# Softplus on ScalarE, filters read from PSUM and running counts kept, in the edge block of a graph-network kernel

## The chip, the cores and the metric

One core of one Trainium2 chip runs the kernel. The metric is the device time of one launch in microseconds, and the median of several runs is compared.

## What is computed

A message-passing layer on 10000 nodes and 10000 edges, followed by two layers of graph attention on the same edges. The change lies in the first layer's edge part. Cut to that, the reference is:

```python
s, v = hs[idx_j], hv[idx_j]                       # gathered rows of node messages, 4 x 32 numbers
ys, yv = Yr_ij[:, 0], Yr_ij[:, 1:4]
t_s1 = s * ys[:, None]
t_s2 = jnp.einsum('efc,ec->ef', v, yv) * IS3
t_v1 = s[:, :, None] * yv[:, None, :]
t_v2 = v * ys[:, None, None]
h = softplus(f_ij @ W1 + b1) - LOG2
Wf = ((h @ W2 + b2) * rcut_ij[:, None]).reshape(-1, F, 6)
edge = [t_s1 * Wf[..., 0], t_s2 * Wf[..., 1], t_v1 * Wf[..., 2:3], t_v2 * Wf[..., 3:4], ...]
agg = segment_sum(edge, idx_i)                    # F = 32
```

Only the first four filters reach the result. The attention layers want the edges in order of their target, so the kernel also sorts the edges by `dst` on the chip.

## The kernel before

The edges are 80 tiles of 125 (`TILES`, `PARTS`), in 20 groups of four (`GROUPS`, `GROUP`). The function `l0_edges` is one block: each of the five engines has its own instruction queue, everything is unrolled, and semaphores join the queues. Before it, a block makes the node messages; after it `l0_nodes` uses the sums. A barrier of all engines stands at either end of a block.

For each group `g` the edge work is this. SP loads `radial` and zeroes a part of the table `agg` that a later stage needs. TensorE makes the hidden sums (`hidden_of`, into `psH`). ScalarE takes Abs, Exp and Ln of them into `mag`; VectorE adds max(z, 0) and the constant (`half`, L511 and L514) to give `hidden`. TensorE multiplies that by the second weight (`filters`, into `psW`), VectorE multiplies `psW` by `rcut` into `filt` (L805), then forms the products of message, filter and `y` (`products`, L812 to L823). TensorE adds up rows of the same source in a tile (`sums`), ScalarE copies the sums out (`evacuate`, L753), and GpSimd adds each tile to the table in memory with an indirect DMA (`scatter`, L970). GpSimd also gathers the messages three groups ahead (`gather`, L959). A scatter waits until the scatter two tiles earlier has landed.

The sort is spread over the same groups. `COUNTED` and `RANKED` say how many groups' worth of sort work stands behind each edge group: counting behind groups 0 to 7 (two and three in turn), ranking behind 8 to 19 (two each, one at the end). Each destination is split into a row (of 80) and a column (of 125), and both are made into one-hots. Counting builds both (L843 and L848), counts earlier equal ones in the group, and adds up the one-hots' product over all groups in `psN`. Ranking builds the row one-hots once more, transposes them, looks up each edge's first rank in a table (`look_up`), and adds the group's counts to the table (L698 on TensorE, L879 on VectorE). From the rank come a row and column of the sorted order; VectorE builds 12 one-hots per group of four tiles (L903, L905; eight of them scaled by `src` or `dst`), and a matmul places the pair (`place`, L705).

The order on each engine is written out by hand. VectorE's is `products(g)`, `half(g + 2)`, then the counting or ranking steps. TensorE's is `hidden_of(g + 2)`, `filters(g + 1)`, `sums(g)`, sort steps. ScalarE's is the softplus of `g + 2`, `evacuate(g)`, and copies of the transposed one-hots. In the trace all buffers of the sort carry the name `xT`, since they are cut from that tile's space.

## Time and profile before

| | us |
|---|---|
| median of 3 runs | 3953.28 |
| lowest and highest | 3948.8, 3969.81 |
| the profiled execution | 3949.77 |
| its span, first to last instruction | 3948.0 |

Over the span TensorE is busy 2922.4 us (74%), VectorE 2041.9 (52%), ScalarE 1488.2 (38%) and GpSimd 1633.3 (41%). These shares average over many stages with different limits. The block of this case takes about a ninth of the span, between some 230 and 703 us, so its own windows and timelines have to be read. Start times are from the span's start. A row of the timeline gives start, duration, engine, line and operation, and in brackets the idle time of the engine ahead of it.

### The profile page before, as it was taken

To read this page: it belongs to the slowest core of one execution; us is meant where nothing else is said; L and a number is where in the kernel's file an instruction comes from. 1 tells how busy PE (TensorE), PEld (TensorE's weight loads), DVE (VectorE), ACT (ScalarE), POOL (GpSimd) and SP (SyncE) were. 2 spreads that over 40 slices of the span, in tenths; PEclk is the share of its full clock that TensorE was granted. 3 is DMA by queue.
4 is the path that set the end of the run, shared out by engine and by line. 5 is a ranking of instruction groups with operands and counts; after the bars stand their busy time and mean duration, and the time that the engine had idled before them with its cause. 6 is when DMAs were issued, how large, how long until landed. Compare 5 with 4: busy or idle time off the path is not lost. (4 is left out here: it accounts for less than half of the span.)

```text
span 3948.0 us, 58271 instructions
## 1 busy us (share of the span) xinstructions
PE 2922.4 (74%) x12770; PEld 2233.9 (57%) x12770; DVE 2041.9 (52%) x4156; ACT 1488.2 (38%) x2297; POOL 1633.3 (41%) x1341
## 2 busy tenths in 40 slices
PE   3636665577698997884897597989978839966933
PEld 2324554355476775663786555767756628854533
DVE  3637666465221223555564685432235556645978
ACT  3623321477343332332332622333423313335265
POOL 2337754111000445773785061004457728841611
PEclk8755676688799998997999798999989969987955
DMA  7845542677223224774444853223257734457567
GB/s 205 264 154 106 97 88 41 165 218 208 79 92 96 81 91 142 217 209 114 117 130 109 203 172 97 91 86 93 91 160 217 213 94 127 130 133 183 182 200 218
DMA packets 328993, 563.93 MB, mean 143 GB/s; under 512 B 164241, under 2 KB 175894, under 8 KB 311366
## 3 DMA queue, kind: packets, MB, share of 16 engines
q1 hardware_dynamic: 144728, 392.10, 33.7%
q0 software_dynamic: 183488, 165.52, 17.5%
q10 hardware_dynamic: 650, 5.00, 0.4%
q14 instruction: 93, 0.76, 0.1%
q8 instruction: 34, 0.56, 0.1%
HBM read 294.00 MB, written 282.70 MB: 146 GB/s over the span
## 5 line engine op out<-in xcount | busy, mean ns | idle before, releaser
L1544 PE MATMUL psP<-w_high,x_high 128*125 128x512 f32 x1920 | 779.5, 406 | 203.5 <-PEq L1540 201.4
L1544 PE MATMUL psP<-w_high,x_low 128*125 128x512 f32 x1920 | 767.4, 400 | 0.0
L1544 PE MATMUL psP<-w_low,x_high 128*125 128x512 f32 x1920 | 765.5, 399 | 0.0
L1496 DVE TENSOR_TENSOR x_low<-xT,x_high 128x1000 fp32r<-128x1000 f32 (+1 forms) x320 | 300.6, 940 | 737.6 <-DVEq L1494 737.5
L1454 ACT ACTIVATE row<-psP 125x512 f32<-125x512 f32 x480 | 287.4, 599 | 813.3 <-ACTq L1453 813.3
L1544 PEld LDWEIGHTS psP<-w_high,x_high 128*125 128x125 f32 x1920 | 361.8, 188 | 347.9 <-issue 263.2
L1488 POOL TENSOR_TENSOR row<-row,bias_row 125x512 f32<-125x512 f32 x160 | 206.7, 1292 | 784.8 <-POOLq L1487 784.8
L1544 PEld LDWEIGHTS psP<-w_high,x_low 128*125 128x125 f32 x1920 | 361.4, 188 | 92.9
L1544 PEld LDWEIGHTS psP<-w_low,x_high 128*125 128x125 f32 x1920 | 362.4, 189 | 85.2
L1444 ACT ACTIVATE x_high<-xT 128x1000 fp32r (+3 forms) x320 | 266.0, 833 | 162.1 <-ACTq L1439 136.4
L1736 POOL DMA_INDIRECT v_rows<-v,src_i x160 | 211.7, 1323 | 174.6 <-issue 154.8
L1868 PE MATMUL psY<-wo_high,a_high 128*125 128x512 f32 x640 | 266.7, 417 | 0.1
L1579 POOL DMA_INDIRECT q_rows<-q,dst_ext x160 | 213.6, 1335 | 123.9 <-issue 83.1
L1868 PE MATMUL psY<-wo_high,a_low 128*125 128x512 f32 x640 | 254.5, 398 | 0.0
L1868 PE MATMUL psY<-wo_low,a_high 128*125 128x512 f32 x640 | 253.7, 396 | 0.0
L1744 POOL DMA_INDIRECT agg<-y_rows,row_i x160 | 207.8, 1299 | 70.7 <-issue 46.2
L1579 POOL DMA_INDIRECT k_rows<-k,src_i x160 | 214.1, 1338 | 49.8 <-issue 46.7
L970 POOL DMA_INDIRECT agg_l<-summed,scat_i x80 | 162.4, 2031 | 168.2 <-issue 159.5
L1828 ACT ACTIVATE y_rows<-psY 125x512 f32<-125x512 f32 x160 | 95.8, 599 | 265.0 <-ACTq L1824 265.0
L1934 PE MATMUL psT_x<-ident,attn_rows 125*128 125x125 f32 x640 | 107.8, 342 | 112.9 <-PEq L1932 64.7
L1794 DVE TENSOR_TENSOR a_low<-psT_o,a_high 128x500 fp32r<-128x500 f32 x160 | 108.6, 679 | 158.6 <-DVEq L1793 158.6
L1589 DVE TENSOR_TENSOR q_rows<-q_rows,k_rows 125x512 f32<-125x512 f32 x160 | 111.1, 694 | 131.1 <-DMA k_rows<-k,src_i 130.4
(301 smaller groups left out, 5246.6 us busy)
## 6 DMA issues: line engine op xcount, KB each, us to landing
k<-row SPq DMA_DIRECT2D x160, 224.0 KB
q<-row SPq DMA_DIRECT2D x160, 224.0 KB
v<-row SPq DMA_DIRECT2D x160, 224.0 KB
attn_rows<-agg SPq DMA_DIRECT2D x40, 896.0 KB
x_rows<-x_rows SPq DMA_DIRECT2D x80, 448.0 KB
agg_l<-xT SPq DMA_DIRECT2D x40, 448.0 KB
agg<-xT SPq DMA_DIRECT2D x20, 896.0 KB
xin_d<-in_x SPq DMA_DIRECT2D x40, 448.0 KB
```

Of the source, the lines that this page charges most:

```text
L970: nc.gpsimd.indirect_dma_start(out=T.agg_l0[j % 2][:, :], out_offset=bass.IndirectOffsetOnAxis(ap=T.scat_i[:, tile:tile + 1], axis=0), in_ ...
L1444: nc.scalar.activation(x_high[:, b], xs, ACT.Copy).then_inc(s["high_done"], 1)
L1454: nc.scalar.activation(row[:, b], psP[n][0:PARTS], ACT.Copy).then_inc(adone, 1)
L1488: nc.gpsimd.tensor_tensor(row[:, b], row[:, b], bias_row[:], ALU.add).then_inc(row_ready[b], 1)
L1496: nc.vector.tensor_tensor(x_low[:, b], xs, x_high[:, b], ALU.subtract).then_inc(s["split_ready"], 1)
L1544: last = nc.tensor.matmul(psP[k % 4][0:PARTS], x[:, b, c, j * PARTS:(j + 1) * PARTS], w[:, c], start=n == 0, stop=n == len(parts) - 1)
L1579: nc.gpsimd.indirect_dma_start(out=rows[:, b], out_offset=None, in_=table[:, :], in_offset=bass.IndirectOffsetOnAxis(ap=index, axis=0), bo ...
L1589: nc.vector.tensor_tensor(q[:, b], q[:, b], k[:, b], ALU.mult).then_inc(done, 1)
L1736: nc.gpsimd.indirect_dma_start(out=v[:, n], out_offset=None, in_=T.v[:, :], in_offset=bass.IndirectOffsetOnAxis(ap=T.src_i[:, t:t + 1], ax ...
L1744: nc.gpsimd.indirect_dma_start(out=T.agg[:, :], out_offset=bass.IndirectOffsetOnAxis(ap=T.row_i[:, t:t + 1], axis=0), in_=y[:, n], in_offs ...
L1794: nc.vector.tensor_tensor(a_low[:, b], psT[b][:], a_high[:, b], ALU.subtract).then_inc(s["split_ready"], 1)
L1868: last = nc.tensor.matmul(psY[b][0:PARTS], a[:, b, c], w[:, c], start=k == 0, stop=k == len(parts) - 1)
```

## The change

Six things change, all in `l0_edges` but for one line ahead of it.

- The softplus is made by ScalarE alone. It takes Abs and Relu from the sums, then Exp, then Ln(0.5 x + 0.5), which holds the constant. The two addends are not added: `filters` multiplies both `hidden` and `mag` by the weight, in eight matmuls in place of four. Group 1 has a PSUM bank of its own for its sums.
- `rcut` is multiplied into `y` once, in the block before. `products` reads the filters from `psW` itself, and frees that bank only behind its last product.
- The row one-hots of all groups are kept from counting, and not built again.
- In counting, each group's running counts are copied out by ScalarE (`keep_counts`) and put back into `psN` by a matmul with the identity. The kept ones, with the first ranks added at once, are the tables for ranking, so the additions there fall away.
- In ranking, VectorE makes the row and the column one-hots of four tiles in one instruction each, and ScalarE makes the eight scaled copies (`pairs_of`). The look-ups have two banks.
- `COUNTED` and `RANKED` are new: counting two each behind groups 0 to 9, ranking behind 10 to 19.

```diff
+            nc.vector.tensor_tensor(T.y[:], T.y[:], bcast(T.rcut[:], 4), ALU.mult).then_inc(done, 1)
...
-    COUNTED = (2, 3, 2, 3, 2, 3, 2, 3) + (0,) * 12
-    RANKED = (0,) * 8 + (2, 2, 2, 2, 2, 2, 2, 2, 2, 2, 2, 1)
+    COUNTED = (2,) * 10 + (0,) * 10
+    RANKED = (0,) * 10 + (3, 2, 2, 2, 2, 2, 2, 2, 3, 3)
...
                 for j in range(GROUP):
-                    last = nc.tensor.matmul(psW[0:PARTS, j], hidden[:, g % 2, j * PARTS:(j + 1) * PARTS], W.w2[:, 0:4 * F],
-                                            start=True, stop=True)
+                    cols = slice(j * PARTS, (j + 1) * PARTS)
+                    nc.tensor.matmul(psW[0:PARTS, j], hidden[:, g % 2, cols], W.w2[:, 0:4 * F], start=True, stop=False)
+                    last = nc.tensor.matmul(psW[0:PARTS, j], mag[:, g % 2, cols], W.w2[0:F, 0:4 * F], start=False, stop=True)
...
+                if q > 0:
+                    nc.tensor.matmul(psN, T.ident[0:ROWS, 0:ROWS], counts[:, q - 1], start=True, stop=False)
                 for j in range(GROUP):
-                    add = nc.tensor.matmul(psN, in_row[:, q % 2, j], in_column[:, q * GROUP + j],
-                                           start=q == 0 and j == 0, stop=q == GROUPS - 1 and j == GROUP - 1)
+                    add = nc.tensor.matmul(psN, in_row[:, q, j], in_column[:, q * GROUP + j],
+                                           start=q == 0 and j == 0, stop=j == GROUP - 1)
...
-                pe.wait_ge(s["table_ready"], 1)
-                for j in range(GROUP):
-                    last = nc.tensor.matmul(psN, in_row[:, q % 2, j], in_column[:, q * GROUP + j], start=j == 0, stop=j == GROUP - 1)
-                last.then_inc(s["psU_ready"], 1)
...
             def softplus(g):
-                halves(act, None, g)[0]()
+                nc.scalar.activation(small, hidden_sums(g), ACT.Abs, bias=W.b1[:, 0:1]).then_inc(adone, 1)
+                nc.scalar.activation(hidden[0:F, g % 2], hidden_sums(g), ACT.Relu, bias=W.b1[:, 0:1]).then_inc(adone, 1)
...
+                nc.scalar.activation(small, small, ACT.Exp, scale=-1.0).then_inc(adone, 1)
...
+                nc.scalar.activation(small, small, ACT.Ln, bias=half[:, 0:1], scale=0.5).then_inc(s["hidden_ready"], 1)
...
+            def pairs_of(q):
+                for j in range(GROUP):
+                    tile = q * GROUP + j
+                    for k, value in ((0, T.src_f[:, tile:tile + 1]), (1, T.dst_f[:, tile + 1:tile + 2])):
+                        nc.scalar.activation(pair_hot[:, q % 2, j, k * TILES:(k + 1) * TILES], col_hot[:, q % 2, j], ACT.Copy,
+                                             scale=value).then_inc(adone, 1)
...
-                do(tt(filt[:].rearrange("p j k f -> p j (k f)"), psW[0:PARTS], bcast(rcut, 4 * F), ALU.mult))
-                dve.sem_inc(s["psW_free"], 1)
...
                 do(stt(out[:, :, 1], dot[:], 1.0 / math.sqrt(3.0), filt[:, :, 1], ALU.mult, ALU.mult))
+                dve.sem_inc(s["psW_free"], 1)
...
-                    hots.append(ts(row_hot[:, q % 2, j], iota, to_row[:, tile:tile + 1], None, ALU.is_equal))
-                    for k, value in ((0, T.src_f[:, tile:tile + 1]), (1, T.dst_f[:, tile + 1:tile + 2])):
-                        hots.append(ts(pair_hot[:, q % 2, j, k * TILES:(k + 1) * TILES], iota[:, 0:TILES], to_col[:, tile:tile + 1],
-                                       value, ALU.is_equal, ALU.mult))
+                do(tt(row_hot[:, q % 2], iota.unsqueeze(1).to_broadcast([PARTS, GROUP, PARTS]), bcast(to_row[:, tiles], PARTS), ALU.is_equal),
+                   tt(col_hot[:, q % 2], iota[:, 0:TILES].unsqueeze(1).to_broadcast([PARTS, GROUP, TILES]), bcast(to_col[:, tiles], TILES),
+                      ALU.is_equal))
...
-                if g + 2 < GROUPS:
-                    half(g + 2)
                 for q in of(COUNTED, g):
                     count_group(q)
```

VectorE before, in a ranking group, from the end of the softplus half to the first of the twelve one-hots (L893 to L897 turn ranks into rows and columns):

```order
L514 SCALAR_TENSOR_TENSOR hidden<-mag,hidden 32x500 [waits dve_done]
L843 TENSOR_TENSOR xT<-xT 125x320 [waits dve_done,in_row_free]
L879 TENSOR_TENSOR xT<-xT,psU 80x125 [waits dve_done,psU_ready]
L889 SCALAR_TENSOR_TENSOR xT<-psG,xT 125x125 [waits dve_done,psG_ready]
L889 SCALAR_TENSOR_TENSOR xT<-psG,xT 125x125 x3
L893 TENSOR_TENSOR xT<-xT 125x4 [waits dve_done]
L894 TENSOR_SCALAR xT<-xT 125x4 [waits dve_done]
L895 TENSOR_SCALAR xT<-xT 125x4 [waits dve_done]
L896 TENSOR_SCALAR xT<-xT 125x4 [waits dve_done]
L897 SCALAR_TENSOR_TENSOR xT<-xT 125x4 [waits dve_done]
L903 TENSOR_SCALAR xT<-xT 125x125 [waits dve_done,hot_free]
L905 TENSOR_SCALAR xT<-xT,src_f 125x80
```

VectorE now, from the last product of such a group to its two one-hots:

```order
L861 SCALAR_TENSOR_TENSOR edge<-dot,psW 125x4x32 [waits dve_done]
L918 SCALAR_TENSOR_TENSOR xT<-psG,xT 125x125 [waits dve_done,psG_ready]
L918 SCALAR_TENSOR_TENSOR xT<-psG,xT 125x125 x3
L922 TENSOR_TENSOR xT<-xT 125x4 [waits dve_done]
L923 TENSOR_SCALAR xT<-xT 125x4 [waits dve_done]
L924 TENSOR_SCALAR xT<-xT 125x4 [waits dve_done]
L925 TENSOR_SCALAR xT<-xT 125x4 [waits dve_done]
L926 SCALAR_TENSOR_TENSOR xT<-xT 125x4 [waits dve_done]
L929 TENSOR_TENSOR xT<-xT 125x500 [waits dve_done,hot_free]
L930 TENSOR_TENSOR xT<-xT 125x320
```

The softplus half, the row one-hots and the table step have gone; the twelve comparisons are two.

TensorE before, from the filters of the next group to the first placing:

```order
L651 MATMUL psW<-w_15,hidden 125x128 [waits hidden_ready,psW_free]
L651 MATMUL psW<-w_15,hidden 125x128 x3
L661 MATMUL psR<-edge,xT 125x256 [waits edge_ready,psR_free]
L661 MATMUL psR<-edge,xT 125x256 x3
L684 MATMUL psG<-xT 125x125 [waits row_T_ready,psG_free]
L684 MATMUL psG<-xT 125x125 x3
L692 MATMUL psT_s<-ident,xT 80x125 [waits in_row_ready]
L692 MATMUL psT_s<-ident,xT 80x125 x3
L698 MATMUL psU<-xT 80x125 [waits table_ready]
L698 MATMUL psU<-xT 80x125 x3
L705 MATMUL psP<-xT 125x160 [waits hot_ready]
L705 MATMUL psP<-xT 125x160 x3
```

TensorE now, at the same place:

```order
L661 MATMUL psW<-w_15,hidden 125x128
L662 MATMUL psW<-w_15,mag 125x128
L661 MATMUL psW<-w_15,hidden 125x128
L662 MATMUL psW<-w_15,mag 125x128
L671 MATMUL psR<-edge,xT 125x256 [waits edge_ready,psR_free]
L671 MATMUL psR<-edge,xT 125x256 x3
L702 MATMUL psG<-xT 125x125 [waits row_T_ready,psG_free]
L702 MATMUL psG<-xT 125x125 x3
L708 MATMUL psT_s<-ident,xT 80x125 x4
L715 MATMUL psP<-xT 125x160 [waits pair_ready]
L715 MATMUL psP<-xT 125x160 x3
```

The `mag` matmuls stand among the filters, the additions L698 have gone, and the placing waits for ScalarE instead of VectorE.

ScalarE before, a ranking group:

```order
L499 ACTIVATE mag<-psH,b_14 32x500 [waits psH_ready,mag_free]
L502 ACT_TABLE_LOAD [waits act_done]
L502 ACTIVATE mag<-mag 32x500
L505 ACT_TABLE_LOAD [waits act_done]
L505 ACTIVATE mag<-mag 32x500
L753 ACTIVATE summed<-psR 125x512 [waits psR_ready,summed_free]
L753 ACTIVATE summed<-psR 125x512
L769 ACTIVATE xT<-psT_s 80x500 [waits act_done,psT_ready]
L769 ACTIVATE xT<-psT_s 80x500 [waits psT_ready]
```

ScalarE now, the same with the first two of 16 scaled copies:

```order
L757 ACTIVATE mag<-psH,b_14 32x500 [waits act_done,psH_ready,hidden_free]
L758 ACTIVATE hidden<-psH,b_14 32x500
L762 ACT_TABLE_LOAD [waits act_done]
L762 ACTIVATE mag<-mag 32x500
L764 ACT_TABLE_LOAD [waits act_done]
L764 ACTIVATE mag<-mag,half 32x500
L773 ACTIVATE summed<-psR 125x512 [waits psR_ready,summed_free]
L773 ACTIVATE summed<-psR 125x512
L810 ACTIVATE xT<-psT_s 80x500 [waits act_done,psT_ready]
L791 ACTIVATE xT<-xT,src_f 125x80 [waits hot_ready]
L791 ACTIVATE xT<-xT,dst_f 125x80
```

The table loads are the same two; a Relu and the copies are new, and the next softplus stands behind a wait for VectorE's `hot_ready`.

## Rows read from the trace of the kernel before

**Rows 1.** Windows: length, then busy us (instructions) of PE, PEld, DVE, ACT, POOL; PEclk, DMA share, GB/s.
```profile
303.86:454.20 150.34, 100.73 (x347) 71.05 (x346) 107.51 (x314) 46.19 (x59) 110.36 (x64) 0.56 0.51 99
454.20:641.60 187.40, 123.82 (x558) 102.51 (x556) 128.47 (x488) 53.19 (x71) 107.19 (x64) 0.73 0.41 82
```

**Rows 2.** Timeline of GpSimd: first scatters of groups 0, 1, 9, 17, 19.
```profile
286.15 2.04 POOL L970 DMA_INDIRECT agg_l<-summed,scat_i  x1 [34.97 <-issue]
...
303.86 2.15 POOL L970 DMA_INDIRECT agg_l<-summed,scat_i  x1 [1.12 <-issue]
...
454.22 2.07 POOL L970 DMA_INDIRECT agg_l<-summed,scat_i  x1 [0.30 <-issue]
...
641.63 1.99 POOL L970 DMA_INDIRECT agg_l<-summed,scat_i  x1 [11.20 <-issue]
...
648.68 1.97 POOL L970 DMA_INDIRECT agg_l<-summed,scat_i  x1 [2.78 <-DMA agg_l<-summed,scat_i]
...
684.27 1.98 POOL L970 DMA_INDIRECT agg_l<-summed,scat_i  x1 [5.96 <-issue]
```

**Rows 3.** The scatter's line, issue to landing.
```profile
DMA to landing us min/median/max: 5.9/6.2/11.5
```

**Rows 4.** Timeline of ScalarE: a softplus, and the copying out of group 9.
```profile
278.02 0.67 ACT L499 ACTIVATE mag<-psH,b 32x500 f32<-32x500 f32 x1 [30.29 <-ACTq L498]
...
282.11 0.62 ACT L505 ACTIVATE mag<-mag 32x500 f32<-32x500 f32 x1
...
439.75 1.08 ACT L753 ACTIVATE summed<-psR 125x512 f32<-125x512 f32 x2 [0.90 <-ACTq L750]
```

**Rows 5.** Groups of ScalarE instructions by shape: busy, mean ns, idle before.
```profile
L1444 ACT ACTIVATE x_high<-xT 128x1000 fp32r x152 | 158.3, 1042 | 70.9 <-ACTq L1439 50.7 <-ACTq L1442 20.2
...
L1444 ACT ACTIVATE x_high<-xT 128x500 fp32r x152 | 94.9, 625 | 69.0 <-ACTq L1439 68.5 <-ACTq L1456 0.5
...
L1185 ACT ACTIVATE h_d<-xin_d,shift_d,rstd_d 125x512 f32<-125x512 f32 x80 | 62.4, 804 | 4.2 <-ACTq L1182 4.2
```

**Rows 6.** Timeline of TensorE: the block's start, then two ranking groups.
```profile
275.96 1.84 PE L643 MATMUL psH<-radial,w 20*32 20x500 f32 x2 [31.16 <-PEq L642]
277.73 2.07 PE L651 MATMUL psW<-w,hidden 33*125 33x128 f32 x8
279.73 3.78 PE L661 MATMUL psR<-edge,xT 125*125 125x256 f32 x8
286.21 1.93 PE L669 MATMUL psU<-xT 125*80 125x125 f32 x8 [2.71 <-PEq L667]
...
577.14 2.17 PE L705 MATMUL psP<-xT 125*125 125x160 f32 x8
...
590.19 1.11 PE L684 MATMUL psG<-xT 80*125 80x125 f32 x8 [1.63 <-PEq L682]
...
598.13 2.02 PE L684 MATMUL psG<-xT 80*125 80x125 f32 x8 [4.45 <-PEq L682]
```

**Rows 7.** Timeline of VectorE: one ranking group.
```profile
579.45 0.69 DVE L805 TENSOR_TENSOR filt<-psW,rcut 125x512 f32<-125x512 f32 x1 [0.35 <-DVEq L804]
...
584.08 0.29 DVE L823 SCALAR_TENSOR_TENSOR edge<-dot,filt 125x128 f32<-125x128 f32 x1
...
587.40 0.49 DVE L843 TENSOR_TENSOR xT<-xT 125x320 f32<-125x320 f32 x1 [0.54 <-DVEq L841]
...
588.97 0.29 DVE L889 SCALAR_TENSOR_TENSOR xT<-psG,xT 125x125 f32<-125x125 f32 x1 [0.35 <-DVEq L885]
...
591.83 0.28 DVE L903 TENSOR_SCALAR xT<-xT 125x125 f32<-125x125 f32 x1 [0.26 <-DVEq L899]
...
595.35 0.49 DVE L843 TENSOR_TENSOR xT<-xT 125x320 f32<-125x320 f32 x1 [0.35 <-DVEq L841]
...
603.16 0.69 DVE L805 TENSOR_TENSOR filt<-psW,rcut 125x512 f32<-125x512 f32 x1 [0.35 <-DVEq L804]
```

**Rows 8.** Timeline of VectorE: the first copy behind the block.
```profile
703.31 0.20 DVE L1001 COPY src_i<-rows 125x80 int32<-125x80 int32 x1 [20.06 <-PEq L593]
```

More of the change, by code:

```diff
@@ L535, in l0_edges @@
     hidden = sb("hidden", [F + 1, 2, GROUP * PARTS])
-    filt = sb("filt", [PARTS, GROUP, 4, F])
+    half = sb("half", [F, 1])
     s_filt = sb("s_filt", [PARTS, GROUP, 2, F])
@@ L564, in l0_edges @@
     iota, mask, upper, ones = carve(PARTS, [COLS]), carve(PARTS, [GROUP * PARTS]), carve(ROWS, [ROWS]), carve(PARTS, [COLS])
-    count, running, start = (carve(ROWS, [COLS]) for _ in range(3))
+    running = carve(ROWS, [COLS])
     offset = carve(ROWS, [1])
@@ L642, in hidden_of @@
                 pe.sem_inc(s["psH_free"], -1)
-                nc.tensor.matmul(psH[:], W.w1[:], radial[:, g % 2], start=True, stop=True).then_inc(s["psH_ready"], 1)
+                nc.tensor.matmul(hidden_sums(g), W.w1[:], radial[:, g % 2], start=True, stop=True).then_inc(s["psH_ready"], 1)
             def filters(g):
@@ L757, in evacuate, with keep_counts @@
                 act.sem_inc(s["summed_ready"], 1)
+            def keep_counts(q):
+                act.wait_ge(s["counted"], 1)
+                act.sem_inc(s["counted"], -1)
+                nc.scalar.activation(counts[:, q], psN, ACT.Copy)\
+                    .then_inc(s["counts_all"] if q == GROUPS - 1 else s["counts_kept"], 1)
+            def pairs_of(q):
+                act.wait_ge(s["hot_ready"], 1)
+                act.sem_inc(s["hot_ready"], -1)
+                for j in range(GROUP):
[3 more added lines that the diff above has]
+                                             scale=value).then_inc(adone, 1)
+                finished(2 * GROUP)
+                act.sem_inc(s["pair_ready"], 1)
+            act.wait_ge(ones_ready, 1)
+            act.sem_inc(ones_ready, -1)
             for g in range(2):
@@ L764, in _ @@
                 evacuate(g)
+                for q in of(COUNTED, g):
+                    keep_counts(q)
                 for q in of(RANKED, g):
```

155 lines of the change are left out of this document (72 added, 83 removed).

## Prediction, made before the changed kernel was run

> **What bounds the kernel now.** The change lies in one block, `l0_edges`. The page's list of costly lines shows none of its arithmetic near the top, so I asked first for windows of time. The block makes 20 groups of four tiles. For each, VectorE multiplies gathered messages by filters, TensorE sums equal sources, ScalarE copies the sums out, and GpSimd adds them to the table with four scatters while it issues four gathers for three groups later. Beside that, a sort runs: groups are counted in the first half, then ranked and placed in the second. GpSimd's first scatter of group 0 starts at 286.15, that of group 19 at 684.27, and the next block's first VectorE copy at 703.31 [rows 2, 8].
>
> Two regimes show, and the windows view cut at GpSimd's group starts gives both [rows 1]. From 303.86 to 454.20 eight groups take 150.34, 18.8 us each. From 454.20 to 641.60 eight take 187.40, 23.4 us each.
>
> In the second, GpSimd idles. Its 64 instructions are busy 107.19, 13.4 us a group, and each is followed by an issue gap of 0.3 that it never goes below: 2.4 more. That is 15.8 of 23.4. VectorE sets the pace there: its timeline from one group's first product to the next, 579.45 to 603.16, is 23.7 us of work in a row with small gaps [rows 7].
>
> In the first, the reader should compare two clocks. ScalarE had copied out group 9's sums at 439.75 + 1.08 = 440.8 [rows 4], but GpSimd scattered that group only at 454.22 [rows 2]: 13 us late. So GpSimd, not VectorE, is the bound by then. It is not busy all that time: 110.36 busy plus 64 gaps of 0.3 (19.2) is 129.6 of 150.34. The other 20.8, or 2.6 us a group, are waits. A scatter waits until the one two tiles before it has landed; those land 5.9 us after issue at best, 11.5 at worst [rows 3], and are issued about 8 us apart, so a late one stalls the queue. SP's zero fill of `agg`, a piece for each group, shares the DMA engines. This floor of GpSimd matters most for the change, because VectorE's savings end at it.
>
> **The change part by part.** All durations are of the profiled execution, 3949.77 us, with a span of 3948.0.
>
> VectorE, ranking groups. From the period of 23.7: the filter copy L805 goes, 0.69 and its drain of 0.35, 1.0. The softplus half goes: from 584.08 + 0.29 to 587.40, wait included, 3.0. The row one-hots and the table step go, from 587.40 to 588.97, 1.57, twice, 3.1. The twelve small comparisons, from 591.83 to 595.35 less a gap of 0.35, take 3.2. Two broadcast ones replace them: 500 elements at about the 0.69 of the 512-element L805 and 320 at the 0.49 of L843, 1.1 overlapped. That is 2.1, twice, 4.2 [rows 7]. Sum removed: 11.3. VectorE then needs 23.7 - 11.3 = 12.4 us a group, below GpSimd's 15.8 even without DMA waits. In counting groups it is busy 107.51 / 8 = 13.4 us now [rows 1], and loses the copy and the softplus half while going from two or three counts a group to two. It has no part in the bound after that.
>
> Filters from PSUM: three products read it. L889, 125 elements from PSUM, takes 0.29; L823, 128 from SBUF, also 0.29 [rows 7]. I take zero; at worst each read costs the whole 0.35 drain, 1 us a group, still hidden. The Trainium skill's "VectorE: DVE Perf Modes" (Rules for kernel authors) advises against this edit: matmul output used by many operations is to be copied to SBUF first. Its cycle table (The TRN2 errata) charges 62 cycles more for a PSUM source, an estimate of 0.2 us a group for three reads; that would be hidden as well, and the sum would be the same.
>
> The price of that edit is elsewhere: the one bank `psW` stays taken until the group's last product. TensorE's filters of the next group wait behind it, and its sums, counts and look-ups are queued behind those. With GpSimd setting the pace there are some 5 us of slack for VectorE's group, so I price this at nothing, and its failure below.
>
> TensorE gains four filter matmuls a group, from 2.07 to 4.1 us, and a matmul by the identity for each count, 2 of 8 instructions of the 1.93 for a count, 0.5. It loses the additions L698, 1.9 each by the same shape in counting [rows 6]. In counting the granted clock was 0.56, mostly the low level of 1.2 GHz [rows 1]. At that level a counting group needs 1.8 + 4.1 + 3.8 + 2 x 2.4 = 14.5. A ranking group needs 1.8 + 4.1 + 3.8, then twice look-up 2.0, transposes 1.0 (half as many instructions of that shape) and placing 2.2: 20.1, or some 19.3 once the modelled ends, which overlap the next start by 0.2, are taken off. At the high clock a look-up is 1.1 against 2.0, so the same group needs about 12. In ranking the granted clock was 0.73 [rows 1], near the middle: I take 16, under GpSimd's floor, and keep 19.3 as the far bound.
>
> ScalarE gains one activation of 32x500 in the softplus, 0.7; two count copies in counting groups; and 16 copies of 80 elements with a scale in ranking groups. Table loads stay at two a softplus (order of instructions). No such small copy is in the trace. 1000 elements take 1.04, 500 take 0.63, so 0.21 is fixed and 80 elements come to 0.28; the far bound is the 0.80 of a 512-element one with scale and bias [rows 5]. I take 0.29, 2.3 us for eight, nearer the first row by size. Softplus (from 278.02 to 282.73 now) 5.4, copies 1.1, row transposes 1.2, pairs 4.6, and about 0.3 for each of six waits: 14.1, under the floor. With 0.80 it would be 22. Behind `pairs_of`, which waits for VectorE's `hot_ready`, stands the next softplus; it is needed a group later.
>
> GpSimd keeps its 160 instructions, and SP its order: the third `radial` still comes in behind the `dst_tiled` loads, so TensorE's start at 275.96 stays [rows 6]. There the doubled filters stand ahead of the first sums, +2.0: group 0 scatters at 288.2. The extra multiplication of `T.y` before the block costs 0.4, which that wait hides.
>
> **The sum.** Groups 0 to 9 at GpSimd's pace. I take 18.5, just under the 18.8 measured, since its first gaps were waits for data: 185. Groups 10 to 16: 15.8 of its own plus DMA waits of 2.0, between 0 and the 2.6 of the other window, nearer to that since the zero fill goes on: 17.8, 124.6. So group 17 starts at 288.2 + 309.6 = 597.8. Groups 17 and 18 have scatters alone, two per 648.68 - 641.63 = 7.05, so 14.1 each [rows 2]: group 19 at 626.0. From its start to the next block is 703.31 - 684.27 = 19.0: 645.0. VectorE's ranking ends beside these scatters. The block ends 58.3 us earlier, and the profiled execution of 3949.77 would be 3891.5. The median of the three runs is 3.5 higher (3953.28), giving 3895; I say **3893**.
>
> What is late next is GpSimd: VectorE gives up 11.3 of its 23.7 us in a ranking group, and 23.4 - 17.8 = 5.6 of them arrive.
>
> **The rivals.**
> Short DMA waits. With VectorE's tensor_scalar runs gone and the phases moved, scatters might land within their 8 us. Against it: they did not in the window where GpSimd was behind. Price: 16.4 in place of about 18.2 over 17 groups, 31 us: 3862. The Trainium skill's "SBUF — State Buffer" (Who interferes with whom) says that a VectorE instruction in a two-port mode, which tensor_scalar can enter, blocks GpSimd from writing DMA descriptors. By it the removed ones would help here.
> TensorE at the low clock: 19.3 a group from 10 to 17, and 24 for group 18, which ranks three times. From 288.2 + 185 = 473.2 that puts group 19 at 473.2 + 154.4 + 24 = 651.6, and the block's end at 670.6, less the lead that ScalarE's copies have by then, 13 us today: 658, or 3907.
> ScalarE in the small copies, 0.6 to 0.7 each: 19 to 21 a group. Nine groups of 20 from 473.2, 19.0 for the end, less that lead: 659, 3908, and up to 3918.
> Nothing reaches the end, or nearly: the new broadcasts and waits leave ranking groups over 22 us. From 473.2, nine of 22 and 19.0 end at 690, 13 us earlier than now: 3940.
> Slower than before: the one `psW`. If the softplus of the next group but one is not done when the bank comes free, products, filters, softplus and both rankings go in series: 4.3 + 4.1 + 5.4 + 2 x (4 + 2.3) + sums 3.8 = 30 us a group. It decides from 21.6 us a group on: (703.3 - 19.0 - 28.2 - 288.2) / 17. At 30 in the ranking half alone the block would end at 473.2 + 270 + 19 = 762, +59: 4010. Against it: TensorE issues `hidden_of(g+2)` before `filters(g+1)`, so the softplus has a whole group.
>
> **How the numbers follow.** Forecast 60%, short waits 12%, TensorE 13%, ScalarE 6%, little reaches the end 6%, slower 3%. The forecast's own bounds (waits of 1.3 to 3.0 us in groups 10 to 16, 17.5 to 19.2 before) give 3878 to 3907. The range reaches to the low-clock and the dearer copies above and to the short waits below: 3860 to 3920. Within 0.5% (20 us, about what a measurement of this kernel can tell from no change) lies only part of the little-reaches case. Faster 0.92, same 0.05, slower 0.03.
>
> **What would show it.** Scatter starts of groups 3 to 16 at 17.5 to 18.8 us apart, in both halves alike, with GpSimd's own idle time at 0.3 a piece and a few stalls of 1 to 5; ScalarE's copies finished a good while before; VectorE under 80% busy with its idle time at `psW` or `edge_free`; the first scatter at 288; L791 near 0.3. I am wrong if GpSimd waits for `summed_ready` in ranking groups: then the engine that ends ScalarE's copy last is the cause, and TensorE's granted clock or L791's mean says which.

## The result, and the profile after

| | before | the change |
|---|---|---|
| median of 4 runs, us | 3959.04 | 3916.92 |
| lowest and highest | 3948.8, 3969.81 | 3911.44, 3924.47 |
| ratio, 95% interval | | 0.99, 0.9879 to 0.9922 |
| the profiled execution's span | 3948.0 | 3916.4 |
| first scatter | 286.15 | 290.78 |
| first copy of the next block | 703.31 | 662.18 |

The change takes 42 us off, 1.0%; the forecast had been 3893, so 24 more than was predicted remain. The block ends 41.1 us earlier, which is about the difference of the medians. (The two spans differ by 31.6 only: behind the block, in code that is the same, the profiled execution of the change ran some 10 us longer. The comparisons below therefore go by the block's own times. All of them are of one profiled execution each.)

The windows at GpSimd's group starts [rows 1] now read as follows: length, then busy us of PE, PEld, DVE, ACT, POOL; PEclk, DMA share, GB/s.

```profile
308.44:454.61 146.17, 109.89 (x364) 74.84 (x362) 73.18 (x208) 54.98 (x82) 112.20 (x64) 0.64 0.52 102
454.61:603.74 149.13, 122.18 (x483) 91.23 (x483) 66.93 (x274) 80.59 (x178) 107.25 (x65) 0.66 0.51 95
```

Eight groups take 146.2 in the first (150.3 before) and 149.1 in the second (187.4 before). VectorE's busy time in the second fell from 128.47 to 66.93, near half. GpSimd's timeline has the same places as [rows 2], and the start of group 18.

```profile
290.78 2.07 POOL L980 DMA_INDIRECT agg_l<-summed,scat_i  x1 [38.73 <-issue]
...
308.44 1.99 POOL L980 DMA_INDIRECT agg_l<-summed,scat_i  x1 [0.30 <-issue]
...
454.61 1.99 POOL L980 DMA_INDIRECT agg_l<-summed,scat_i  x1 [0.79 <-issue]
...
603.74 1.99 POOL L980 DMA_INDIRECT agg_l<-summed,scat_i  x1 [1.68 <-issue]
...
624.81 1.97 POOL L980 DMA_INDIRECT agg_l<-summed,scat_i  x1 [9.51 <-issue]
...
643.17 1.98 POOL L980 DMA_INDIRECT agg_l<-summed,scat_i  x1 [6.30 <-issue]
```

Group 18 starts behind 9.5 us in which GpSimd waited, and group 19 behind 6.3. The forecast had GpSimd busy with scatters alone there. What it waits for is ScalarE's copy of the sums, which ends 1.5 and 1.3 us before these two scatters, and that waits for TensorE. In the groups ahead it is the same but for GpSimd's own stalls: from group 11 on the copies end 18.6 to 20.9 us after one another, and GpSimd starts each group 1.3 to 3.7 us behind them. TensorE's timeline shows the block's start [rows 6], and one ranking group:

```profile
276.87 1.84 PE L652 MATMUL psH<-radial,w 20*32 20x500 f32 x2 [30.87 <-PEq L651]
278.63 0.79 PE L661 MATMUL psW<-w,hidden 33*125 33x128 f32 x2
279.35 0.79 PE L662 MATMUL psW<-w,mag 32*125 32x128 f32 x2
...
284.35 3.78 PE L671 MATMUL psR<-edge,xT 125*125 125x256 f32 x8
...
508.84 1.02 PE L652 MATMUL psH<-radial,w 20*32 20x500 f32 x2
512.97 0.76 PE L661 MATMUL psW<-w,hidden 33*125 33x128 f32 x2 [3.12 <-PEq L658]
513.66 0.78 PE L662 MATMUL psW<-w,mag 32*125 32x128 f32 x2
...
518.66 3.77 PE L671 MATMUL psR<-edge,xT 125*125 125x256 f32 x8
522.23 1.88 PE L702 MATMUL psG<-xT 80*125 80x125 f32 x8
```

The eight filter matmuls (two records each) start 0.715 us after one another: 5.7 us, from 278.63 to 284.35 and again from 512.97 to 518.66. The four of before took 2.0 [rows 6]. And they are issued only after 3.12 us of waiting at L658, which is the wait for `psW_free`. VectorE's timeline over the same stretch says who holds that bank, and who waits in turn:

```profile
508.81 0.42 DVE L850 TENSOR_TENSOR s_filt<-msg,psW 125x256 f32<-125x256 f32 x1 [0.56 <-DVEq L843]
...
512.39 0.29 DVE L861 SCALAR_TENSOR_TENSOR edge<-dot,psW 125x128 f32<-125x128 f32 x1
...
524.26 0.29 DVE L918 SCALAR_TENSOR_TENSOR xT<-psG,xT 125x125 f32<-125x125 f32 x1 [6.69 <-DVEq L914]
...
528.75 0.42 DVE L850 TENSOR_TENSOR s_filt<-msg,psW 125x256 f32<-125x256 f32 x1 [0.56 <-DVEq L843]
```

This is a ring: a loop of waits that starts and ends where the bank is freed. Its steps can be added. The last product reading `psW` ends at 512.68. Filters of the next group 512.97 to 518.66, 5.7. Sums to 522.23, 3.6. Look-up until VectorE can rank at 524.26, 2.0. Ranking and its one-hots, to the next products at 528.75, 4.5. Products 3.9 and the signal 0.3. Together 20.0, and the first products of the two groups are 528.75 - 508.81 = 19.94 apart. Nobody is busy all of that time: VectorE idles 6.7 before the look-up, TensorE 3.1 before the filters. Over the ranking half the list of waits says the same:

```profile
DVE xT L918 <- DVEq L914: 41.2, 13, 6.8
ACT summed L773 <- ACTq L771: 36.1, 6, 6.3
...
PE psW L661 <- PEq L658: 20.9, 7, 3.1
```

(window 470 to 600; total us, times, longest). In the window from the filters' first start to the sums TensorE's granted clock is 0.50, the low level of 1.2 GHz, behind that pause of 3.1:

```profile
512.97:518.66 5.69, 5.69 (x16) 3.89 (x16) 3.37 (x15) 3.42 (x4) 3.99 (x3) 0.50 0.81 160
```

### The profile page after: what moved, and what is told of

Its sections match the earlier page's. It is cut to its first block and busy times, and to the rows that moved or that the text cites. A ratio compares the mean times of both kernels' runs of the same rounds, so it can differ in the third digit from the quotient of the medians.

```text
span 3916.4 us, 58046 instructions
## 1 busy us (share of the span) xinstructions
PE 2957.3 (76%) x12808; PEld 2245.5 (57%) x12808; DVE 1949.9 (50%) x3858; ACT 1547.8 (40%) x2497; POOL 1635.1 (42%) x1341
```

## The experiments

Twelve kernels. All times are medians with the ratio to the kernel before, measured on the same chip in alternation. The kernel before was measured again with each set, with medians of 3947.6 to 3959.0, so the ratios compare better than the medians; the first line has its median beside the change. "Block end" is the start of the first copy behind the block [rows 8] in the profiled execution. How far such a time repeats can be seen where the code is the same: group 10 starts at 470.3 to 475.1 in the change, x2, x4, x6 and y_pairs_back, whose counting halves differ by little or nothing. Block ends less than some 5 us apart are not told apart here. The interval of the change's ratio also overlaps those of x1, x2, x3, x4, x6 and z3, so for these the block's times carry the comparison.

| kernel | median us | ratio, 95% interval | group 10 starts | block end |
|---|---|---|---|---|
| before | 3959.04 | | 471.61 | 703.31 |
| the change | 3916.92 | 0.99, 0.9879 to 0.9922 | 470.25 | 662.18 |
| x1_stack | 3891.57 | 0.9859, 0.9828 to 0.989 | 468.46 | 647.40 |
| x3_pad | 3897.44 | 0.9871, 0.9846 to 0.9895 | 472.21 | 652.09 |
| x6_banks | 3897.58 | 0.9862, 0.9837 to 0.9887 | 475.12 | 652.62 |
| x2_copy | 3900.85 | 0.9874, 0.9854 to 0.9895 | 474.31 | 653.83 |
| x4_actcost | 3912.01 | 0.9911, 0.9886 to 0.9935 | 471.74 | 662.94 |
| y_pairs_back | 3933.52 | 0.9956, 0.9937 to 0.9975 | 472.15 | 682.14 |
| x7_tables | 3956.99 | 1.0016, 1.0 to 1.0032 | 480.07 | 709.66 |
| y_fills | 3919.03 | 0.9924, 0.99 to 0.9948 | 472.12 | 675.37 |
| z1_quarters | 3866.51 | 0.9776, 0.9759 to 0.9792 | 450.37 | 611.99 |
| z2_quarters_banks | 3863.97 | 0.9773, 0.9754 to 0.9791 | 451.16 | 612.85 |
| z3_after_quarters | 3905.57 | 0.9878, 0.9846 to 0.9909 | 451.85 | 646.98 |
| z4_before_quarters | 3955.62 | 1.0008, 0.9992 to 1.0025 | 469.89 | 702.49 |

One column more can be worked out from the table, from group 10's start to the block's end: 231.7 us before, 191.9 in the change, 191.2 in x4 and 195.1 in z3, but 177.5 to 179.9 in x1, x2, x3 and x6, and 161.6 and 161.7 in z1 and z2. Each of the four ways to relieve the ring thus ends at the same next bound, and the paced fill lowers that one.

### Shorter filters: x1_stack and x3_pad

x1 keeps both addends in one tile of 65 rows (small half, relu half, ones), so four matmuls do what eight did:

```diff
-                    nc.tensor.matmul(psW[0:PARTS, j], hidden[:, g % 2, cols], W.w2[:, 0:4 * F], start=True, stop=False)
-                    last = nc.tensor.matmul(psW[0:PARTS, j], mag[:, g % 2, cols], W.w2[0:F, 0:4 * F], start=False, stop=True)
+                    last = nc.tensor.matmul(psW[0:PARTS, j], hidden[:, g % 2, cols], w2_twice[:], start=True, stop=True)
```

> The changed kernel with four filter matmuls of 65 rows a group instead of eight of 33 and 32: ScalarE writes the Relu to partitions 0 to 31 and the logarithm to 32 to 63 of one tile, and the weight stands there twice. In the changed kernel the filters take 5.7 us a group and scatters in the ranking half start 19.1 us apart. Ring theory (in ranking, filters wait for the last product since psW is one bank, sums and look-ups are queued behind them, VectorE waits for the look-up, then ranks, then multiplies): filters fall to about 2.1, the ring loses 3.6 us and GpSimd's own 17.5 to 18 becomes the period; first scatter at about 287.2 instead of 290.8, block end about 640 instead of 662, time about 3895. GpSimd theory (its own pace and DMA waits set 19.1): only the start moves, 3.6 us, about 3913. ScalarE theory: the same, about 3913.

x3 keeps eight, and only gives `mag` a 33rd row of zeros, so that both kinds load 33 rows:

```diff
-    mag = sb("mag", [F, 2, GROUP * PARTS])
+    mag = sb("mag", [F + 1, 2, GROUP * PARTS])
...
-                    last = nc.tensor.matmul(psW[0:PARTS, j], mag[:, g % 2, cols], W.w2[0:F, 0:4 * F], start=False, stop=True)
+                    last = nc.tensor.matmul(psW[0:PARTS, j], mag[:, g % 2, cols], W.w2[:, 0:4 * F], start=False, stop=True)
```

> The changed kernel with the mag operand padded by a row of zeros to 33 rows, so that all eight filter matmuls have the same rows and the same weight. If the switch between 33 and 32 rows makes each weight load wait (an idle time of 0.23 us stands before each pair in the trace), the filters fall from 5.7 to about 4.1 us, the ring by 1.6, the time by 15 to 20 us to about 3899. If it is the accumulation into one piece of the bank or something else about the pairs, nothing moves: 3917, filters 5.7.

TensorE's first filter line by form, window 470 to 600, of x3, and then TensorE's timeline at its filters:

```profile
L661 PE MATMUL psW<-w,hidden 33*125 33x128 f32 x62 | 19.2, 408 | 19.8 <-PEq L658 19.8
```

```profile
510.87 0.76 PE L661 MATMUL psW<-w,hidden 33*125 33x128 f32 x2 [3.35 <-PEq L658]
511.42 0.63 PE L662 MATMUL psW<-w,mag 33*125 33x128 f32 x2
511.85 0.63 PE L661 MATMUL psW<-w,hidden 33*125 33x128 f32 x2
...
514.54 3.78 PE L671 MATMUL psR<-edge,xT 125*125 125x256 f32 x8
```

The matmuls now follow each other after 0.43 instead of 0.715, and the eight take 3.7 instead of 5.7, although one row more is loaded and multiplied. So it is the switching between weights of 33 and of 32 rows that costs some 0.29 a matmul, not their number. The wait for `psW` stays (19.8 us against 20.9): the ring is shorter, not open. Two microseconds less in the ring brought the block's end 10 us forward over ten ranking groups, no more because GpSimd then sets the pace: in x3 every copy of the ranking half is ready 6 us or more before its scatter. x1, with filters of 1.9 at the block's start, gives 15. There ScalarE's copies are ready 11 to 17 us before the scatters of groups 2 to 18, so GpSimd is the bound, as forecast. Its block end of 647.40 is 2.4 from the 645.0 of the forecast, but by terms that cancel in part: groups 0 to 9 take 3.0 less than forecast, groups 10 to 16 take 130.1 for 124.6.

### The bank: x6_banks and x2_copy

x6 gives `psW` two banks (the look-ups get one in place of two, and group 1's sums lose theirs). x2 leaves one bank but undoes the edit "read from PSUM":

```diff
+                do(copy(filt[:].rearrange("p j k f -> p j (k f)"), psW[0:PARTS]))
+                dve.sem_inc(s["psW_free"], 1)
...
                 do(stt(out[:, :, 1], dot[:], 1.0 / math.sqrt(3.0), filt[:, :, 1], ALU.mult, ALU.mult))
-                dve.sem_inc(s["psW_free"], 1)
```

> The changed kernel with two banks for psW in turn and one for the look-ups (the second hidden bank goes too). Filters keep their 5.7 us. Ring theory: the filters of the next group no longer wait for the last product, so they run while VectorE ranks; VectorE's 12.4 and TensorE's 16 to 20 a group no longer stand in series. Period 17.5 to 18.5, block end 640 to 650, time 3897 to 3907. If TensorE's own length at the low clock is the bound instead of the ring, the period stays at 19 or above and the time at 3917. GpSimd theory: 3917.

> The change, except that VectorE again copies psW to SBUF (filt, without the factor) and frees the bank at once; the products read the copy. If the ring of VectorE, TensorE and ScalarE through the one bank made the changed kernel's ranking groups late, this frees TensorE about 4 us earlier at the price of a copy of 0.7 and its drain of 0.35 on VectorE: like the version with two banks, filter instructions near 0.41 us each, ranking groups 17 to 19 us apart, the block's end near 654 instead of 662.2, 3899 us, a ratio of 0.985 to 0.988. If holding the bank costs nothing and only the length of the filters counts, the copy adds 1 us a group on VectorE and the block ends at 662 to 672, 3917 to 3927.

Both end the block 8 to 10 us earlier, though their group 10 starts 4 to 5 us later than the change's. In x6 no filter waits for `psW`, and TensorE's timeline shows what that does to a matmul; the windows below it (length, busy, PEclk as the third figure from the end) give the clock:

```profile
505.77 0.48 PE L661 MATMUL psW<-w,hidden 33*125 33x128 f32 x2
506.18 0.48 PE L662 MATMUL psW<-w,mag 32*125 32x128 f32 x2
...
508.90 0.78 PE L662 MATMUL psW<-w,mag 32*125 32x128 f32 x2
```

```profile
505.77:508.23 2.46, 2.46 (x14) 1.73 (x13) 1.41 (x6) 1.93 (x3) 2.16 (x2) 1.00 0.70 118
508.23:513.18 4.95, 4.95 (x13) 3.73 (x13) 0.97 (x2) 3.20 (x4) 4.30 (x3) 0.51 0.91 209
```

The same alternating matmuls stand 0.41 apart while the granted clock is 1.00, the level of 2.4 GHz, and 0.7 where it is 0.51. In the ranking half of the changed kernel all nine sets of filters follow the wait, and all nine run at 0.50. In x6 none waits; five of the nine run at 0.57 to 1.00, but four at 0.50 again. The change's counting half has seven of ten at 0.50 with no wait for the bank. So the low clock goes with the wait in the ranking half, and that the wait is its cause isn't shown.

What the reads themselves cost is in VectorE's lines by form (window 470 to 600), first of the change, then of x2:

```profile
L851 DVE TENSOR_TENSOR v_filt<-msg,psW 125x384 f32<-125x384 f32 x7 | 3.8, 547 | 0.0
...
L850 DVE TENSOR_TENSOR s_filt<-msg,psW 125x256 f32<-125x256 f32 x7 | 2.9, 420 | 3.9 <-DVEq L843 3.9
```

```profile
L845 DVE COPY filt<-psW 125x512 f32<-125x512 f32 x8 | 5.5, 692 | 3.9 <-DVEq L843 3.9
...
L853 DVE TENSOR_TENSOR v_filt<-msg,filt 125x384 f32<-125x384 f32 x8 | 4.4, 550 | 0.0
...
L852 DVE TENSOR_TENSOR s_filt<-msg,filt 125x256 f32<-125x256 f32 x8 | 3.4, 424 | 4.2 <-DVEq L827 2.5 <-DMA msg<-messages,dst_ext 1.7
```

547 and 420 ns from PSUM, 550 and 424 from SBUF (and 287 against 292 for the last product, L861): the reads cost nothing. The copy costs 692 ns and pays for itself, because it frees the bank some 3 us earlier than the last product does (3.9 us of products less the copy). The advice in the Trainium skill's "VectorE: DVE Perf Modes" (Rules for kernel authors), to copy matmul output to SBUF first, gives the faster kernel here by the block's end (653.83 against 662.18; the intervals of the two ratios overlap), but not for the cost of the read.

### ScalarE and VectorE: x4_actcost and y_pairs_back

x4 adds eight more scaled copies per ranking step (half of a group's ranking work) on ScalarE, into a tile that nobody reads. y_pairs_back takes all sixteen of a group from ScalarE and has VectorE make them by comparisons with a factor, as before.

```diff
+                        nc.scalar.activation(twice[:, 2 * j + k], col_hot[:, q % 2, j], ACT.Copy, scale=value).then_inc(adone, 1)
```

```diff
-                   tt(col_hot[:, q % 2], iota[:, 0:TILES].unsqueeze(1).to_broadcast([PARTS, GROUP, TILES]), bcast(to_col[:, tiles], TILES),
-                      ALU.is_equal))
+                    *(ts(pair_hot[:, q % 2, j, k * TILES:(k + 1) * TILES], iota[:, 0:TILES], to_col[:, q * GROUP + j:q * GROUP + j + 1],
+                         value, ALU.is_equal, ALU.mult)
...
```

> The changed kernel with eight more 80-element copies on ScalarE in each ranking step, into a spare tile, whose results are not used: about 2.1 us a step, 4.1 us a group. ScalarE theory: each ranking group grows by 4.1, +41 us, about 3958. Ring theory: the softplus is needed a group later and the placing stands behind the look-ups, so most of it hides: +0 to +10 us, 3917 to 3927. GpSimd theory: 3917.

> The change, except that VectorE makes the eight scaled one-hots of a ranking step itself (eight comparisons with a factor, 0.28 each, for the one broadcast comparison of 0.49) and ScalarE none. VectorE gets about 1.8 us more per step, 3.6 to 4 per group; if the ring with VectorE in it sets the ranking groups' 19.3 us, these become 22 to 23.5 and the block ends 25 to 40 us later, at 687 to 702: 3942 to 3957 us, a ratio of 0.995 to 1.0. If VectorE had slack there, as the forecast took it to have, nothing moves: 662 and 3917.

ScalarE's timeline in the change, and a line by form of the added copies in x4, window 470 to 600:

```profile
505.21 0.35 ACT L791 ACTIVATE xT<-xT,src_f 125x80 f32<-125x80 f32 x1
505.46 0.35 ACT L791 ACTIVATE xT<-xT,dst_f 125x80 f32<-125x80 f32 x1
```

```profile
L794 ACT ACTIVATE twice<-xT,src_f 125x80 f32<-125x80 f32 x52 | 18.1, 348 | 0.0
```

A copy lasts 0.35 and follows its neighbour after 0.25. Twice as many moved the block's end by 0.8 us, which is nothing that can be told: ScalarE's copies are not in the ring's way. With the work on VectorE (y_pairs_back) the block ends 20 us later, less than the 25 to 40 expected for it, most ranking groups are 20.6 to 21.9 apart, and GpSimd's scatter starts 1.4 us after ScalarE's copy in nearly all of them. That ScalarE's copies bound the ranking half is refuted; that VectorE's part lies in the ring is shown. It also sizes the edit: without it, 20 of the block's 41 us are lost again. The softplus, the kept row one-hots and the kept counts were not taken back one by one, so how they share the rest stays open.

### The placement alone: x7_tables

```diff
-    COUNTED = (2, 3, 2, 3, 2, 3, 2, 3) + (0,) * 12
-    RANKED = (0,) * 8 + (2, 2, 2, 2, 2, 2, 2, 2, 2, 2, 2, 1)
+    COUNTED = (2,) * 10 + (0,) * 10
+    RANKED = (0,) * 10 + (3, 2, 2, 2, 2, 2, 2, 2, 3, 3)
```

> The kernel before with only COUNTED and RANKED of the change: two counts behind each of groups 0 to 9, ranking behind 10 to 19 as (3, 2, ..., 3, 3). VectorE's ranking step of 6.6 us stands one more time in group 10 and two more times in groups 18 and 19, and two groups rank no longer. If VectorE's total work decides, the second half has the same 20 rankings in ten groups instead of twelve: 23.7 for the groups with two, 30 for those with three, and an end of 703 plus 5 to 20 us: 3958 to 3975, 1.0 to 1.005. If the placement gives part of the change's gain by itself, it is below 3950.

It gives nothing by itself, and the block ends 6.4 us later. That is in keeping with VectorE's total deciding, but doesn't show it: the time is lost before group 10, which starts 8.5 us later, while GpSimd scatters 13 to 18 us behind the copies of groups 4 to 9, and the rest of the block takes 229.6 us against 231.7.

### GpSimd's floor and the zero fill: y_fills, z1 to z4

The forecast's last unknown was the 2.0 to 2.6 us a group by which GpSimd's floor lay over its own 15.8. y_fills is x1 with SP's zero fill of `agg` taken away from beside groups 0 to 9 and doubled beside 10 to 19:

```diff
-                zero_rows(sp, T, T.agg, D, g, zeroed)
+                for n in (2 * g - GROUPS, 2 * g + 1 - GROUPS):
+                    if n >= 0:
+                        zero_rows(sp, T, T.agg, D, n, zeroed)
```

> The version with 65-row filter matmuls, except that SP issues no zero fill of agg beside groups 0 to 9 and two pieces with each of groups 10 to 19. If the zero fill's traffic makes scatters land late in the first half (the prediction's DMA waits, 2.0 to 2.6 us a group), groups 1 to 9 come 15.8 to 16.5 us apart instead of 18.2, so group 10 starts near 450 instead of 468.5, and what is gained may be lost again in the second half with twice the fill, up to 2.5 us a group. If the waits come from the gathers and scatters alone, the first half stays at 18.2 and the second too.

GpSimd's timeline of it, first scatters of groups 3 and 4, then the last of group 6 and the first of group 7, and the scatter's landing times; below, the last scatter of group 2 and the first of groups 3 and 4 in x1:

```profile
337.22 2.00 POOL L983 DMA_INDIRECT agg_l<-summed,scat_i  x1 [0.30 <-issue]
...
353.18 2.00 POOL L983 DMA_INDIRECT agg_l<-summed,scat_i  x1 [0.30 <-issue]
...
397.34 2.17 POOL L983 DMA_INDIRECT agg_l<-summed,scat_i  x1 [0.30 <-issue]
...
409.81 2.00 POOL L983 DMA_INDIRECT agg_l<-summed,scat_i  x1 [8.68 <-issue]
...
DMA to landing us min/median/max: 5.9/6.3/15.7
```

```profile
337.06 2.00 POOL L981 DMA_INDIRECT agg_l<-summed,scat_i  x1 [0.30 <-issue]
...
342.78 2.00 POOL L981 DMA_INDIRECT agg_l<-summed,scat_i  x1 [2.11 <-issue]
...
360.72 1.99 POOL L981 DMA_INDIRECT agg_l<-summed,scat_i  x1 [1.88 <-issue]
```

Without fill the groups come 16.0 us apart, GpSimd's own time with not one stall. With a piece each (x1) one scatter in every group from 2 to 13 stalls, 1.7 to 4.5 us, mostly about 2. With two pieces most stalls are 5.3 to 8.7, and five of the nine groups from 6 to 14 take 22.8 to 24.6 (the longest 30.9), so the doubled fill costs far more than the 2.5 us a group expected at most. So the waits are the fill's alone, and they belong to its bursts: one piece is a megabyte in 125 rows, while a scatter behind it has 8 us to land.

x1's group 14 is the exception: it takes 25.6 us, with one stall of 9.8. SP's timeline gives the reason. What holds a piece of fill back is only the load of `radial` ahead of it, and the last load is issued with piece 17; so pieces 17, 18 and 19 and a short rest go within 13 us (two issues a piece, here the first and the last of eight).

```profile
536.42 0.35 SPq L61 DMA_DIRECT2D agg<-xT  x1
...
549.44 4.37 SPq L62 DMA_DIRECT2D agg<-xT  x1
```

SP's order is the same in every kernel whose fill isn't paced, so the burst stands in the ranking half of them all; group 14 takes 22.0 us in the change and 23.3 to 25.9 in x2, x3, x4, x6 and y_pairs_back.

z1 is x1 with each piece cut into four, each issued when one more scatter has been (the first eight at once):

```diff
-                zero_rows(sp, T, T.agg, D, g, zeroed)
+                for k in range(4):
+                    if 4 * g + k >= 8:
+                        sp.wait_ge(s["paced"], 1)
+                        sp.sem_inc(s["paced"], -1)
+                    rows_dma(sp, T.agg[0:N, :].rearrange("(p t) d -> p (t d)", t=TILES)[:, ds(g * quarter * 4 + k * quarter, quarter)],
+                             T.zeros[:, 0:quarter], zeroed)
...
                                              compute_op=ALU.add).then_inc(added[j % 2], 16)
+                pool.sem_inc(s["paced"], 1)
```

z2 adds the two banks to it, z3 makes this edit alone in the change, and z4 makes it alone in the kernel before.

> The version with 65-row filter matmuls, with each group's zero fill of agg cut into four parts of a quarter of the bytes, one part issued by SP after each scatter (the first eight at once). Without any fill, groups 1 to 6 of an earlier version came 16.0 us apart, and with a whole fill a group 18.2. If it is the burst of a megabyte that makes one scatter land late, the same bytes in four parts leave every scatter within its 8 us: groups 1 to 9 at 16 to 16.8 us, group 10 at 446 to 452, then 17 in the ranking half, the block's end near 625 to 632 instead of 647.4, 3870 to 3877 us, a ratio of 0.980 to 0.982. If the bytes and not the burst cost the time, it stays at 18.2, 647 and 3892.

> The same with two psW banks in addition, so the products' bank is never waited for. If the fill's parts bring GpSimd down to 16 us a group, the ring through psW (17 to 18.8 us a ranking group in the 65-row version) is what bounds the ranking half next, and the second bank is worth up to 1 to 2 us a group there, 5 to 12 us in all; if GpSimd is still the bound, it is within 3 us of the one-bank version.

> The change as it is, with the zero fill alone in paced quarters. Two causes of its shortfall are then apart. If the ring through psW with eight filter matmuls of 0.45 us still sets the ranking groups' 19.1 to 19.8 us whatever GpSimd's floor is, only the counting half gains: group 10 starts near 452 instead of 470, and the block ends near 648, 14 us earlier, 3902 us, 0.986. If the fill's bursts were what made those groups late, they come at 16 to 17 us and the block ends near 630, 3884 us, 0.982.

> The kernel before with the zero fill in paced quarters and nothing of the change. The counting half is GpSimd's and falls from 18.8 towards 16 to 17 us a group; the ranking half is VectorE's, 23.7 us a group, and gains nothing. So the block ends 14 to 22 us earlier, at 681 to 690, 3928 to 3937 us, 0.993 to 0.996. If the counting half was VectorE's too (13.4 us busy and its waits), it gains under 5 us and this is the kernel before within 0.2%.

z1, windows at group starts (1 to 10, 10 to 17) and the scatter's landing:

```profile
304.19:450.37 146.18, 92.53 (x341) 66.99 (x339) 77.85 (x227) 61.21 (x94) 124.23 (x72) 0.63 0.59 114
450.37:562.05 111.68, 82.04 (x408) 68.19 (x409) 69.29 (x278) 82.63 (x185) 94.60 (x56) 0.76 0.60 116
```

```profile
DMA to landing us min/median/max: 5.9/6.2/7.2
```

Nine groups in 146.2 and seven in 111.7: 16.2 and 16.0 us a group. The same bytes are moved (114 GB/s where the change has 102), but no scatter takes over 7.2 us, where it was 12.7 in the change and 16.2 in x1. The block ends at 611.99, 91 us before that of the kernel before, and the kernel takes 3866.5 us. That is more than the 625 to 632 expected for it: of the 35 us that the pacing takes off x1's block, 18 come before group 10, and 9 of the other 17 are group 14's burst, which the expectation had not counted. z2's second bank adds nothing that can be told (2.5 us, intervals on each other): up to group 17 GpSimd is busy or in its 0.3 gaps all the time, and z1's copies are ready 6 us or more before the scatters of groups 1 to 18, so the ring has slack. These two are the fastest kernels of the study.

z3 parts the two causes. With the fill paced, its counting half is GpSimd's at 16.1 us a group. Its ranking half is the ring's, at 18.7 to 20.2, just as in the change, and GpSimd's scatters there start 1.4 us after ScalarE's copies. The timelines of ScalarE and GpSimd at group 14, and the list of waits, window 470 to 600:

```profile
526.83 1.09 ACT L781 ACTIVATE summed<-psR 125x512 f32<-125x512 f32 x2 [5.77 <-ACTq L779]
...
529.34 2.00 POOL L988 DMA_INDIRECT agg_l<-summed,scat_i  x1 [4.05 <-issue]
```

```profile
DVE xT L926 <- DVEq L922: 42.4, 13, 6.9
...
PE psW L669 <- PEq L666: 24.1, 7, 5.0
```

The block ends 15 us before the change's. The ratio, 0.9878, can't be told from the change's 0.99. Behind the block, in the same code, the profiled executions of all kernels take 3240 to 3260 us; z3's takes the longest, the change's comes next, and I have no reason for either.

z4 missed what was expected of it. Landing times were short there too (8.2 at most), yet groups 1 to 9 came 17.9 us apart, and the block ended 0.8 us earlier. With the paced fill, ScalarE's copies of the kernel before are only 1.3 to 5 us ahead of the scatters, where the forecast had seen 13. It had seen them at group 9 alone: in the trace of before the copies end 1.3 to 1.4 us ahead in groups 0 to 2, 5 to 11 in groups 3 to 8, and 13 in group 9. So behind GpSimd stood a second bound of nearly the same height in the counting half, and the ranking half of VectorE took the rest.

## Why the prediction was right or wrong

The range of 3860 to 3920 holds 3916.92, and "faster" was right, but the point of 3893 is 24 us off. That the range holds the result is luck in part: its upper end stood there for the low clock and for dearer copies, and what came was neither; the forecast's own bounds, 3878 to 3907, don't hold it. Of the 24 us, 17.2 are the block's: it ends at 662.18, not at 645.0. The other 6 are mostly the level of the kernel before, whose median was 3953.28 in three runs and 3959.04 in four. The terms of the sum:

| term | forecast | measured | difference |
|---|---|---|---|
| first scatter | 288.2 | 290.78 | +2.6 |
| groups 0 to 9 | 185 | 179.47 | -5.5 |
| groups 10 to 16 | 124.6 | 133.49 | +8.9 |
| group 17 to 19 | 28.2 | 39.43 | +11.2 |
| to the block's end | 19.0 | 19.01 | 0 |

**Filters "from 2.07 to 4.1 us"** was the first miss. The count was right and the duration wrong: twice the matmuls took 5.7, since 33 and 32 rows alternate. x3_pad, with equal rows, takes 3.7. This makes 1.6 of the first scatter's 2.6; the other 0.9 is TensorE's start, 276.87 against 275.96.

**"The one bank `psW` stays taken ... I price this at nothing"** is the step that failed. The slack of 5 us was taken against VectorE's 12.4 us of work, but the ring does not run over VectorE's work alone: filters, sums, look-up, ranking and products stand in series, 20.0 us. x6 and x2, which free the bank, and x1 and x3, which shorten the filters, all move the block's end by 8 to 15 us. It needs both, the long filters and the held bank. The slower-than-before rival named the bank, but with the softplus and both rankings in the series; it priced 30 where the real ring has 20, below its own threshold of 21.6. So the mechanism existed and the size was between the two prices given.

**Groups 10 to 16 at 17.8**: they take 19.1, by the ring. The rival "TensorE at the low clock" had 19.3 a group, the nearest, and 3907. It has a part of the mechanism: the filters and sums do run at 0.50. But TensorE was not busy all the time; it waits 20.9 us at `psW` in seven groups. The rival of dear copies, 3908 up to 3918, holds the time, and its mechanism is refuted by x4. (The ring itself takes 20; GpSimd began group 10 8.3 us behind the copy and group 17 only 1.3, and these 7 us of lead are why its scatters show 19.1.) The sign that was named for being wrong did come, GpSimd waiting for the copies; of the two causes offered with it, the copies' 0.35 is cleared, and the clock of 0.50 alone would have named TensorE's length, where it was the wait in front of it. **Groups 17 and 18 at 14.1 each** failed for the same reason, with 21.1 and 18.4: where the ring is the bound, the copies have no lead. Group 17's 21.1 is the ring once more; in group 18 no filters of a next group are left, but two of its three rankings stand in series before the last products. In x1 and z1, where GpSimd is the bound, they take 14.2 and 14.3, as forecast.

**Groups 0 to 9** came out at 17.9 a group for 18.5. That GpSimd sets that pace is confirmed by y_fills. That it did so alone in the kernel before is not confirmed: see z4, and the leads of 1.4 us in its first groups.

**GpSimd's own 15.8 us and DMA waits of 2.0** were right for the counting half: 16.0 without fill, 18.2 with it in x1. In x1's ranking half, groups 10 to 16 take 18.6 each for the forecast's 17.8, by the burst in group 14. The rival of short waits (3862) did not come in the change, and its second reason did not either. There the Trainium skill's "SBUF — State Buffer" (Who interferes with whom) was drawn on, and the row does not bear it out: the change took 24 tensor_scalar one-hots a group from VectorE, while GpSimd's 64 instructions are busy 107.19 in [rows 1] and its 65 are busy 107.25 after, and the waits stayed. They came from the fill. Once its bursts were gone, x1's 3892 became 3866.5, near the rival's number of 3862.

**ScalarE's copies at 0.29**: they start every 0.25 us, so eight take 2.1. Right, and x4 shows that even twice that is hidden. **Filters read from PSUM at zero**: right, by the three rows above. **VectorE gives up 11.3 us**: busy 16.1 us a group in [rows 1]'s second window, 8.4 now, which is 7.7 less; the 11.3 also counted waits and gaps. Its own work of one group in a row, products 3.9 and two rankings of 4.5, is 12.9 for the 12.4 forecast. In place of the rest, it waits 41.2 us for look-ups in seven groups.

## What to carry to other kernels

Before an edit makes a buffer stay taken for longer, walk the loop that starts and ends at its release, through every engine, and add the durations; compare this sum with the period, not each engine's own work. When a queue is paced by small transfers with a fixed time to land, bulk transfers beside it should be cut and paced by that queue: here the same bytes in quarters ended the block 35 us earlier. And behind the bound that is removed another may be as high: the paced fill was worth those 35 us with the shortened ring, 15 in the change, and nothing in the kernel before.

## What the runs showed that I had not expected

- Matmuls of small f32 tiles with weights of 33 and 32 rows in turn start 0.715 us apart at the low level (0.50 granted) and 0.41 at the high one. With 33 rows in both they start 0.43 apart at the low level.
- A megabyte of fill issued at once beside the scatters delays one of them by about 2 us, at most 4.5; two megabytes mostly delay one by 5.3 to 8.7, and three in a row by 9.8 in x1. In pieces of a quarter the longest landing is 7.2 us instead of 16.2, at no smaller rate of bytes.
- Behind TensorE's wait of 3.1 us its granted clock was 0.50 for the whole of the filters and the sums; with the bank free (x6), it was 1.00 for the first six filter matmuls of the group shown, and 0.50 again for all filters of four others.
